# A gated long convolution between two expert stages: products made by VectorE ahead of it, ten heads weighed by GpSimd, and a TensorE loop written out

**Profile.** How to read it: one execution, slowest core, us unless ns; L and a number is a source line. 1 busy time by engine, 2 the same in 40 slices (tenths; PEclk the granted TensorE clock), 3 DMA queues, 4 the chain that set the end, 5 groups by cost and what they waited for, 6 DMA issues and landing times.

```text
span 542.3 us, 8285 instructions
## 1 busy us (share of the span) xinstructions
PE 444.3 (82%) x2522; PEld 298.5 (55%) x2523; DVE 250.0 (46%) x693; ACT 178.9 (33%) x349; POOL 162.3 (30%) x164
## 2 busy tenths in 40 slices
PE   4958888899989715999999997289969797999960
PEld 1426643444444514999999993134347575555530
DVE  2615587666672483221211210899974812222214
ACT  0311564666667301333333330110013123444420
POOL 1000000000000104566666635247610276323230
PEclk9987898999999955999999999669956999999995
DMA  8585876466524992122222215932011044111117
GB/s 254 105 176 98 167 172 136 131 105 145 128 79 158 405 361 59 52 77 67 69 75 66 72 48 158 431 126 51 24 39 40 16 105 99 45 49 43 44 48 233
DMA packets 34017, 64.45 MB, mean 119 GB/s; under 512 B 12171, under 2 KB 26155, under 8 KB 31531
## 3 DMA queue, kind: packets, MB, share of 16 engines
q1 hardware_dynamic: 28806, 49.94, 33.0%
q0 software_dynamic: 5184, 14.16, 9.0%
HBM read 50.50 MB, written 13.39 MB: 118 GB/s over the span
## 4 chain that ended last, share of the span: by engine, by line
PE 68%; DVE 16%; DMA 6%; issue 5%; POOL 2%; ACT 1%; SPq 1%; DVEq 0%; POOLq 0%
PE st_ps L1287 14%; PE bank L1258 11%; PE bank L1263 5%; PE bank L1454 5%; PE st_ps L1322 4%; DVE mx L845 3%; PE st_ps L1436 3%; DVE mx L849 3%; PE bank L1356 2%; PE st_ps L1239 2%; PE bank L1343 2%; PE bank L1367 2%; DMA parts<-results 2%; PE bank L1405 2%; PE bank L1274 2%
## 5 line engine op out<-in xcount | busy, mean ns | idle before, releaser
L1287 PE MATMUL st_ps<-wall,parts 128*128 (+1 forms) x340 | 86.7, 386 | 0.7 <-DVE parts L749 0.7
L493 POOL DMA_INDIRECT results<-parts,dst_row x54 | 52.9, 980 | 87.3 <-ACT parts L1047 87.3
L1287 PEld LDWEIGHTS st_ps<-wall,parts 128*128 128x128 f32 (+1 forms) x340 | 58.6, 190 | 13.6 <-issue 8.6
L1258 PEld LDWEIGHTS bank<-parts,h_sb 128*128 128x128 f32 x496 | 61.7, 196 | 3.3 <-ACT parts L1028 1.8
L1258 PE MATMUL bank<-parts,h_sb 128*128 128x128 f32 x496 | 62.3, 280 | 1.0 <-ACT parts L1028 1.0
L728 DVE COPY h_sb<-wall 128x1024 f32 x31 | 21.5, 694 | 90.3 <-PE bank L1258 89.2
L845 DVE TENSOR_REDUCE mx<-bank 128x2 f32<-128x448 f32 x64 | 38.3, 617 | 31.8 <-PE bank L1405 31.5
L487 POOL DMA_INDIRECT parts<-rows,src_row x31 | 42.9, 1383 | 27.4 <-DVE src_row L713 18.3
L981 ACT ACTIVATE hT<-st_ps 128x256 f32<-128x256 f32 x32 | 11.8, 383 | 101.0 <-PE st_ps L1162 100.9
L1103 ACT ACTIVATE wall<-st_ps 128x1024 f32<-128x1024 f32 x32 | 32.8, 1024 | 26.0 <-PE st_ps L1436 26.0
L1436 PE MATMUL st_ps<-wall 118*128 118x256 bf16 x256 | 39.5, 277 | 0.1
(11 more groups left out here) (178 smaller groups left out, 737.1 us busy)
## 6 DMA issues: line engine op xcount, KB each, us to landing
wall<-in_w_moe SPq DMA_DIRECT2D x8, 1024.0 KB, 6.2
wall<-in_w_moe SPq DMA_DIRECT2D x2, 3072.0 KB, 13.9
wall<-in_w_moe SPq DMA_DIRECT2D x1, 4864.0 KB, 17.2
parts<-results SPq DMA_DIRECT2D x16, 256.0 KB, 4.6
wall<-k_parts_by_row SPq DMA_DIRECT2D x8, 384.0 KB
rows<-h_sb SPq DMA_DIRECT2D x8, 256.0 KB, 5.6
wall<-in_w_moe SPq DMA_DIRECT2D x1, 2048.0 KB, 14.3
wall<-kernels_with_d SPq DMA_DIRECT2D x16, 128.0 KB, 3.3
```

Of the source, the lines that this page charges most:

```text
L493: pool.indirect_dma_start(yd[:, :], bass.IndirectOffsetOnAxis(dst_row[:, t:t + 1], 0), y_sb[p], None).then_inc(m["stored"][p], 16)
L1258: ins = pe.matmul(bk(p)[:, P * i:P * (i + 1)], w1_now[p][:, w0:w0 + P], xTs[p][:, P * c:P * (c + 1)], start=(c == 0), stop=(c == KD - 1))
L1287: ins = pe.matmul(bk(6 + p)[:, 0:D], hidden[p][0:r, P * c:P * (c + 1)], weights[0:r, bass.ds(e, 1), w0:w0 + D].rearrange("p o n -> p (o n) ...
```

**Starting point.**

| | before |
|---|---|
| median of 3 runs | 549.11 us |
| lowest, highest | 543.7, 549.35 us |
| the profiled execution | 544.21 us |
| its span in the profile | 542.3 us |
| TensorE busy | 444.3 us, 82% |
| VectorE busy | 250.0 us, 46% |
| ScalarE busy | 178.9 us, 33% |
| GpSimd busy | 162.3 us, 30% |
| chain that ended last | TensorE 68%, VectorE 16%, DMA 6%, issue 5%, GpSimd 2% |

**Reference program.**

```python
x = x + _L0_xattn_ref(_layernorm(x), ctx_2048, ...)
x = x + _L0_ffn_ref(_layernorm(x), ...)              # 16 experts, 2 of them for each row
x = x + _L1_xattn_ref(ctx_2048, ctx_2048, _layernorm(x), ssm_kernel, D, 8)
x = x + _L1_ffn_ref(_layernorm(x), ...)              # 8 experts, 2 of them for each row, and a shared one
# _L1_xattn_ref(k, v, q, ssm_kernel, D, head_dim):
kv = jnp.einsum('bhil,bhjl->bijhl', k_, v_)          # k and v are the same array here
y = jnp.fft.irfft(jnp.fft.rfft(kv, n=fft_size) * kernel_f, n=fft_size)[..., :L]
out = y + kv * D[None, None, None, :, None]
out = jnp.einsum('bijhl,bhil->bjhl', out, q_)        # q is the layer norm of x
```

**Patch.** VectorE makes the key-value products of all 16 heads inside the first experts' stage, between the stagings of the tiles' weights, each head into a place of its own (heads 2 to 15 into space of first weights no longer used). Twelve of the sixteen Toeplitz matrices are loaded ahead of the first experts' stage. TensorE convolves heads 0 to 6 right behind the first experts, heads 7 and 8 between the two halves of the row transposes, and the rest after them. For ten heads ScalarE copies the result from PSUM, GpSimd multiplies the copy by q in place, and VectorE only sums; six heads go through VectorE as before. In the second experts TensorE's loop is written out tile by tile, and each expert number is read into a register once, two tiles ahead. The memory plan is redrawn to fit; the q and k stores of the attention use two semaphores instead of eight.

```diff
+EARLY_T = 12
...
# VectorE, first experts
-                with dve.Fori(1, n // 2) as i:
-                    stage_w1(2 * i, 0)
-                    stage_w1(2 * i + 1, 1)
-                stage_w1(n - 1, 0)
+                def product(h, c):
+                    slot_no = (h - 2) // 2
+                    if slot_no == 0:
+                        dve.wait_ge(m["w2_done"], T // P)
+                    elif slot_no > 0:
+                        dve.wait_ge(m["w2_done"], 2 * T // P + slot_no + 1)
+                    k = ctx_l[:, c, :, CW * h:CW * (h + 1)]
+                    dve.tensor_tensor(kv[h][:, c, :].rearrange("p (b i j) -> p b i j", b=B, i=CW),
+                                      k.unsqueeze(3).to_broadcast([P, B, CW, CW]),
+                                      k.unsqueeze(2).to_broadcast([P, B, CW, CW]),
+                                      ALU.mult).then_inc(S["kv_done"], 1)
+
+                for t in range(2, n):
+                    stage_w1(t, t % 2)
+                    if t == 6:
+                        dve.wait_ge(S["ctxl_in"], 16)
+                    if 6 <= t < 14:
+                        product((t - 6) // 2, t % 2)
+                    if t >= 20:
+                        product(t - 16, 0)
+                        product(t - 16, 1)
+                product(15, 0)
+                product(15, 1)
...
# SyncE
+            for h in range(EARLY_T):
+                toep_load(h)
             sp.wait_ge(M[0]["w2_done"], MOE[0]["tiles"])
-            for h in range(TB):
-                toep_load(h, h, True)
             results_in(sp, 0)
+            for h in range(EARLY_T, HC):
+                toep_load(h)
...
# GpSimd: no products of keys; instead
+            pow_rstd(pool, 2)
+            def times_q(n, h):
+                pool.wait_ge(S["y_stored"], 2 * n + 2)
+                q = hT[:, :, :].rearrange("p c (b n) -> p c b n", b=B)[:, :, :, CW * h:CW * (h + 1)]
                 for c in range(2):
+                    y = y_conv[h][:, c, :].rearrange("p (b j i) -> p b j i", b=B, j=CW)
+                    pool.tensor_tensor(y, y, q[:, c].unsqueeze(2).to_broadcast([P, B, CW, CW]), ALU.mult
+                                       ).then_inc(S["y_times_q"], 1)
+            pool.wait_ge(S["tr_copied"], 3 * B)
+            for n, h in enumerate(STORED):
+                times_q(n, h)
...
+        STORED = [0, 1, 2, 3, 4, 5, 9, 10, 11, 12]
+        WEIGHED = [6, 7, 8, 13, 14, 15]
+        BANK = [1, 0, 2, 1, 0, 2, 1, 0, 2, 3, 1, 3, 0, 2, 3, 1]
...
# VectorE, convolution
+            def sum_stored(n, h):
+                for c in range(2):
+                    dve.wait_ge(S["y_times_q"], 2 * n + c + 1)
+                    dve.tensor_reduce(convT[:, c, :, CW * h:CW * (h + 1)],
+                                      y_conv[h][:, c, :].rearrange("p (b j i) -> p b j i", b=B, j=CW),
+                                      AX.X, ALU.add).then_inc(S["convT_done"], 1)
             dve.wait_ge(S["tr_copied"], 3 * B)
-            for h in range(TB):
-                weigh(h, h)
-            with dve.Fori(1, HC // TB) as i:
-                for k in range(TB):
-                    weigh(TB * i + k, k)
+            for turn, h in enumerate(WEIGHED):
+                weigh(h, turn)
+                for _ in range((1, 2, 2, 2, 2, 1)[turn]):
+                    sum_stored(done, STORED[done])
+                    done += 1
...
# ScalarE
+            def store_y(h):
+                k = bank_of(h)
+                act.wait_ge(S["conv_done"], 2 * h + 2)
+                for c in range(2):
+                    act.activation(y_conv[h][:, c, :], bk(2 * k + c), ACT.Copy).then_inc(S["y_stored"], 1)
+            for h in range(6):
+                store_y(h)
             copy_rows(act, 2)
+            for h in STORED[6:]:
+                store_y(h)
...
# TensorE, second experts
+            if L == 1:
...
+                for t in range(n):
+                    p = t % 2
+                    turn_h(t, p, t < 2)
+                    if t + 1 < n:
+                        up(t + 1, e_next, 1 - p, t == 0)
+                    e_after = expert(t + 2) if t + 2 < n else None
+                    if t + 2 < n:
+                        turn_x(t + 2, (t + 2) // TU, (t + 2) % TU)
+                    down(t, e_now, p, t < 2)
+                    e_now, e_next = e_next, e_after
+                return
...
# TensorE, convolution: convolve(h) waits for the bank's last user, then as before
-            for h in range(3):
-                convolve(h, 0, h, first=True)
-            turn_rows(pe, 2)
+            for h in range(7):
+                convolve(h)
             pe.wait_ge(M[0]["y_done"], MOE[0]["tiles"])
+            turn_rows(pe, 2, range(4))
+            convolve(7)
+            convolve(8)
+            turn_rows(pe, 2, range(4, B))
             pe.wait_ge(S["tr_copied"], 3 * B)
-            convolve(3, 0, 3, first=True)
-            with pe.Fori(1, HC // TB) as i:
-                for k in range(TB):
-                    convolve(TB * i + k, i, k)
+            for h in range(9, HC):
+                convolve(h)
```

More of the change, by code:

```diff
@@ L57 @@
 LC = 2 * P
-TB = 4
+EARLY_T = 12
 EPS = 1e-5
@@ L210, in build @@
         y_in = [parts[:, B * D * k: B * D * (k + 1)].rearrange("p (b d) -> p b d", b=B) for k in range(2)]
-        moe_w = [wall[:, :].rearrange("p (e n) -> p e n", e=16),
-                 wall[:, 0:8 * 1216].rearrange("p (e n) -> p e n", e=8)]
-        at1 = 8 * 1216
+        w_all = wall[:, :].rearrange("p (e n) -> p e n", e=16)
+        KV_SLOTS = 7
+        at1 = 2048 * KV_SLOTS
+        ctx_l = cT[:, :, :].rearrange("p c (b n) -> p c b n", b=B)
+        slot = [wall[:, 1024 * i: 1024 * (i + 1)].rearrange("p (c n) -> p c n", c=2) for i in range(2 * KV_SLOTS + 2)]
@@ new lines, in build @@
+        kv = [hT[:, i, :].rearrange("p (c n) -> p c n", c=2) for i in range(2)] + slot[0:2 * KV_SLOTS]
+        y_conv = slot[2 * KV_SLOTS:] + slot[0:2 * KV_SLOTS]
+        at1 += 2048
+        prod = [wall[:, at1 + 512 * i: at1 + 512 * (i + 1)] for i in range(2)]
+        convT = wall[:, at1 + 1024: at1 + 3072].rearrange("p (c b n) -> p c b n", c=2, b=B)
+        v_flat = [v_all[:, :, :, :, :].rearrange("p b s g d -> p (b s g d)"),
+                  v_buf[:, :, :, :, :].rearrange("p b s g d -> p (b s g d)"),
+                  wo[:, :, :].rearrange("p c d -> p (c d)")]
@@ L216, in build @@
+        toep = ([v_flat[0][:, 256 * i:256 * (i + 1)] for i in range(4)]
+                + [v_flat[1][:, 256 * i:256 * (i + 1)] for i in range(6)]
+                + [v_flat[2][:, 256 * i:256 * (i + 1)] for i in range(2)]
+                + [wall[:, at1 + 3072 + 256 * i: at1 + 3072 + 256 * (i + 1)] for i in range(4)])
+        at1 += 4096
+        moe_w = [w_all, wall[:, at1:at1 + 8 * 1216].rearrange("p (e n) -> p e n", e=8)]
+        at1 += 8 * 1216
         sgu = wall[:, at1: at1 + 1408].rearrange("p (c n) -> p c n", c=2)
@@ L217, in build @@
         sdn = wall[:, at1 + 1408: at1 + 2176].rearrange("p (c n) -> p c n", c=3)
[L218 to L229, removed]
+        assert at1 + 2176 <= 16 * 2048
+        sh_g = [wall[:, 352 * i: 352 * (i + 1)] for i in range(2)]
@@ L231, in build @@
+        sh_h = [wall[:, 704 + 352 * i: 704 + 352 * (i + 1)] for i in range(2)]
+        sh_T = [wall[:, 1408 + 384 * i: 1408 + 384 * (i + 1)] for i in range(2)]
+        x_tiles = wall[:, 2176: 2176 + D * MOE[1]["tiles"]].rearrange("p (t d) -> p t d", d=D)
         UORDER = [2, 0, 1, 5, 3, 4]
@@ L251, in build @@
                  "oT_done oT_copied wo_done x_added dve_chain pool_chain act_chain "
-                 "lay1_in ctxl_in kv_done conv_done conv_used kpad_in kpad_done kpad_out convT_done back_done back_added "
+                 "lay1_in ctxl_in kv_done conv_done conv_used y_stored y_times_q conv_read kpad_in kpad_done kpad_out convT_done back_done back_added "
                  "out_done sh_up sh_sil sh_act sh_tr sh_trc sh_dn sh_dn_used").split()
@@ L255, in build @@
         stack_in = [sem(f"stack_in_{p}") for p in range(BUFS)]
-        q_out = [sem(f"q_out_{b}") for b in range(B)]
-        k_out = [sem(f"k_out_{b}") for b in range(B)]
+        q_out = [sem(f"q_out_{b}") for b in range(2)]
+        k_out = [sem(f"k_out_{b}") for b in range(2)]
         const_rows = [sem(f"const_rows_{p}") for p in range(BUFS)]
@@ L263, in build @@
         expert_in = sem("expert_in")
-        toep_in = [sem(f"toep_in_{p}") for p in range(TB)]
+        toep_in = [sem(f"toep_in_{i}") for i in range(1 + (HC - EARLY_T) // 2)]
         M = []
@@ L301, in q_store @@
                               q_parts[:, j, 2 * b:2 * b + 2].rearrange("p f m r -> p (f m r)")
-                              ).then_inc(q_out[b], 16)
+                              ).then_inc(q_out[b % 2], 16)
         def k_store(eng, b):
@@ L309, in k_store @@
                               k_parts[:, j, P * b:P * (b + 1)].unsqueeze(1).to_broadcast([P, n, P])
-                              ).then_inc(k_out[b], 16)
```

(125 more changed lines are left out.)

**Estimate beforehand.** The prediction took VectorE to set the end of the convolution and TensorE's holes to cost time in the second experts' loop: 549.1 - 10 - 5 = 534 us, 527 to 542 with 8 chances in 10.

**After the run.** The edit saved 2.8% of the run time.

| | before | after |
|---|---|---|
| median | 549.23 us (4 runs) | 532.48 us (4 runs) |
| lowest, highest | 543.7, 551.46 us | 530.73, 533.61 us |
| the profiled execution | 544.21 us | 533.61 us |
| its span | 542.3 us | 531.7 us |

The ratio is 0.972, with a 95% interval from 0.967 to 0.977: 2.8% faster. The kernel before spreads from run to run: 20 later runs, in two sets with medians of 545.61 (13 runs) and 545.19 us (7 runs), took 542.22 to 549.86 us, and one slow run 551.66. They fill the range between the two levels that the first three runs seemed to show. The execution profiled of it, 544.21 us, is one of its faster ones. So the two traces differ by 10.6 us where the medians above differ by 16.8; against the later medians of the kernel before the gain is about 13 us.

The account below looks back on a forecast made before the run.

Parts of the forecast that it names:

- 44 operations at 0.6 us: Convolution: VectorE keeps 12 products and 32 sums instead of 64 operations, 26 to 28 us for 38, about 10 us less.
- the two stretches it went by: Convolution, 357 to 395 us: VectorE busy 12.00 of 12 and 13.00 of 13 us, TensorE and GpSimd less.
- The early products: First experts: 32 key-value products, 1.04 us each on GpSimd, move to where VectorE is mostly idle and TensorE sets the pace.
- GpSimd's products by q: Convolution: 20 products at 1.04 us make 21 us beside VectorE, fitting under 28 us.
- The feared doubling to 2.1 us: Convolution, slower case: GpSimd's in-place products take twice 1.04 us, ending at 399 instead of 395; kernel 553 us, slower 0.05.
- The start of the convolution: Stays near 357 us: GpSimd no longer disturbs the normalisation, but heads 7 and 8 stand between the transposes in TensorE's queue.
- the one on the second experts' loop: TensorE's loop written out, with fewer, earlier register loads and no branch: 5 us taken as the gain.
- half of the other holes: Second experts' loop: half of the 0.33 us holes before each tile's transposes go, 23 x 0.16 = 3.7 us.
- the turns: Second experts' loop: the longer holes every fourth tile, where it turns, give about 5 x 0.31 = 1.6 us.
- its 15 us: Whole kernel: 10 us from the convolution and 5 from the second experts' loop, taken from 549.1 us.

**Why the prediction was right in sum, and where a step failed.**

**The main cause.** The kernel became faster (532.48 us for 549.23, ratio 0.972) because VectorE, which sets the end of the convolution, does 44 operations there instead of 64. Each takes 0.6 us from start to start, before and after; the stage went from 38.2 us to 26.5, with VectorE busy for 26.42 of them. When all sixteen heads were given back to VectorE, with TensorE again only three heads ahead and the products still made early, the stage took 38.25 us again, without a pause of VectorE, and the kernel 543.42 us. The prediction said so: 44 operations at 0.6 us, 26 to 28 us, about 10 us won; 11.6 were. Two of its readings were off without touching the sum: the operations are issued every 0.60 us and not every 0.64, and TensorE, which it called less busy than VectorE, is at 12.00 of 12 us too from 370 to 382 us, one of the two stretches it went by. Over the whole stage TensorE was busy 35.93 us of the 38.2 before and 18.29 of the 26.5 after. So by estimate VectorE's operations alone would have won only about 2 us; the six heads that TensorE convolves ahead were needed for the rest. No run took one without the other.

**The early products alone won nothing in the convolution.** They were said to be moved under the first experts at no cost, and were: VectorE works 20 us more there, in a stage that TensorE paces. But with GpSimd idle and all heads on VectorE the stage was as long as ever. They matter because they free GpSimd to multiply and TensorE to convolve ahead.

**GpSimd's products by q were mis-sized.** The prediction took 1.04 us each, from the products of keys; they took 1.28 by the rows and 24.57 us for twenty instead of 21. That still fits beside VectorE's 26.5, so the time did not move, but the spare is 2 us and not the 5 to 7 that the prediction's own figures give. The feared doubling to 2.1 us did not come. Why these are slower than the products of keys was not tested.

**The start of the convolution stayed near 357 us**, as said, but out of two parts that cancel. The first experts began 2.6 us later, of which the early Toeplitz loads, which the prediction put at nothing, account for 1.5: held back until four tiles were done, they let the first gathered rows arrive 3.13 us after the issue instead of 4.64. The other 1.1 us are within what the start varies by itself, as it came 2.3 us later in a second trace of the kernel before. And the normalisation got faster, since GpSimd no longer multiplies beside it. VectorE's four scalings of the rows, before and after:

```profile
351.68 4.26 DVE L588 TENSOR_SCALAR h_sb<-x_sb,mv,rstd 128x256 f32<-128x256 f32 x4 [1.13 <-POOL rstd L472]
```

```profile
352.25 1.38 DVE L597 TENSOR_SCALAR h_sb<-x_sb,mv,rstd 128x256 f32<-128x256 f32 x4 [1.13 <-POOL rstd L489]
```

The Trainium skill, page "SBUF — State Buffer", section "SBUF: two separate sides", has a port pair that VectorE and GpSimd share under an exclusive lock, which VectorE needs in a two-port mode or with two SBUF inputs. The trace agrees: these scalings took 4.26 us beside GpSimd and 1.38 without, and in the kernel before the four scalings of the other half, with no product of GpSimd beside them, took 1.38 too. Which of the two conditions they meet is not shown. VectorE's sums, with one input, took 0.676 us beside GpSimd's products and 0.674 with GpSimd idle.

**The step that failed is the one on the second experts' loop**: besides the pauses where the loop turns, half of the 0.33 us holes in TensorE's weight loads, one counted in each tile, were to go with the loop written out ("if half of the other holes go too"). None of the 0.33 us holes went. The prediction read them as the register loads of the expert number, because the profile released them by "issue"; with those loads moved and halved, a tile still took 2.83 us. The holes belong to the 48 rows of one product, the second of a tile's two with the experts' last weights: when that product was given 128 rows, with registers and addresses untouched, both holes of a tile vanished, a tile took 2.49 us and the kernel 526.77 us. What writing the loop out did win are the turns, and these the prediction undersized: 0.5 to 0.8 us each from turn to turn, with the tiles behind them, not 0.31. With the loop put back 3.3 us returned to this stage (the kernel took 536.81 us). So 5 us were forecast and 3.3 came, all of them from the turns.

**What the sum did not have** is the granted clock behind the convolution. From its end to the second experts' first product the kernel took 64.1 us instead of 59.9, with a second stretch at half speed (0.50, 1.2 GHz) that the two traces of before don't show. With TensorE kept busy to the end of the convolution, by nine products that nothing reads, it took 61.0 us, the kernel 532.19; but with all heads on VectorE, where TensorE works nearly to that end anyway, it took 64.5. TensorE's idle stretch at the end of the convolution is not the cause, or not alone; the cause is open.

By the two traces the sum is 11.6 + 3.3 won and 4.2 lost, 10.6 us with the small parts. The medians differ by 16.8, since the kernel before varies by 9 us from run to run and the execution profiled is one of its faster ones. So it was partly luck that the forecast of 534 us came so near: its 15 us were subtracted from 549.1, a median of three runs, where the kernel's later medians are about 545.5 us. Subtracted from the 544.21 us of the profiled execution, they would have given 529 us for the 533.61 of the one profiled after.

**What to carry to other kernels.**

Where one engine is busy without a pause from a stage's first instruction to its last, count its operations and multiply by the spacing of their starts; what is taken off that engine is the gain, and work moved off the others is not, until the next engine sets the end: count its work as well. A hole that a profile puts down to "issue" is not yet explained: look at what shape of operation stands on either side of it before giving it to address or register work. And a loop's turn costs more than its own hole, as the tiles behind it run late too; measure it from turn to turn.

**What the runs showed of the hardware.**

A float32 weight load of 48 rows did not run ahead of the product in front of it, nor did the load of 128 rows behind it: 0.33 us of idle weight loading at each of the two changes, and none with 128 rows throughout, which won 0.34 us a tile although it multiplies 80 rows of zeros. The Trainium skill, page "TensorE: Matmul & The Clock Gate", section "Part 2: What happens when you issue a matmul", lets a weight load be pulled ahead when row groups don't conflict or when it targets the background weights; the holes at these two changes are a case in which that did not happen here. The Trainium skill says on the same page, section "LDWEIGHTS (loading the stationary operand)", that the row count doesn't change its length, and the trace agrees: 0.184 us for 48x128 beside 0.191 for 128x128.

The granted clock behind the same instructions differed between kernels: behind a wait of 3.1 us for VectorE it stayed at 1.00 (2.4 GHz) in both traces of the kernel before and fell to 0.50 (1.2 GHz) in those of the kernel after and its five variants. It also differed between two executions of one kernel: in the 16 us from the first transposes back it was 0.50 in one trace of the kernel before and 0.69 in the other.
